# Mixture-of-experts stage on one Trainium2 core: TensorE issues the next expert's input products between the current expert's output products

## Chip, cores and metric

The kernel runs on one core of one Trainium2 chip. The metric is device time in microseconds (us), taken as the median of several runs; lower is better.

## What is computed

The program is one decoder layer: a state-space scan, a dynamic time warping alignment of a context sequence, and at the end a mixture of experts. Only the last part is touched. There are 4096 tokens of width 256 and 64 experts; each token goes to its two best experts and the two results are added with softmax weights. For the rows x of one expert:

```
h  = silu(x @ w0[e]) * (x @ w1[e])     # 256 -> 512, twice
o  = h @ wo[e]                         # 512 -> 256
out[token] += weight[token, e] * o
```

All of it is float32. One expert has three weight arrays of 512 KB each.

## The kernel before

The function `experts` holds the stage. The experts are ranked by how many rows they have, and 63 of them are written out one after another (index `k`); what is left over runs in a small loop at the end. The list `TURN` alternates a **wide** expert (even `k`, up to 220 rows, later 154 to 134) and a **narrow** one (odd `k`, up to 128 rows). The hidden width of 512 is cut into `FC` = 4 parts of 128, index `m`.

What is done for one expert, with the line of the profile and the engine:

- GpSimd gathers the rows with an indirect DMA into `mo_xg` (L1894, one transfer for a narrow expert, two for a wide one; a ring of `XR` = 4 buffers). SyncE loads the three weight arrays (L1826; a ring of `WRING` = 4 slots). A slot is loaded again when all output products of its last expert are done: `sp.wait_ge(down_mm, ...)`.
- TensorE turns the rows (L1946, `turn`: transposes into the single PSUM buffer `mo_xt_ps`), and VectorE copies them to `mo_xt` (L2057, two buffers).
- For each part `m`, TensorE computes the input products (`up`, L1960, eight matmul instructions into the PSUM bank `mo_h` of that part), ScalarE takes the silu (L2034), VectorE multiplies (L2063, `product`, into `mo_inter`), and TensorE adds the part's output product.
- The output product of a narrow expert (`down`, L1966) gives the rows as they are wanted, in `mo_o_ps`. That of a wide one (`down_wide`, L1974) gives them transposed in `mo_ot_ps`; ScalarE copies that to `mo_ot` (L2044) and TensorE turns it back into `mo_o_ps` (`back`, L1985).
- VectorE copies the result to `mo_o` (L2074, `take_out`), and GpSimd scatters it to DRAM (L1901), again one transfer for a narrow expert and two for a wide one.

Each engine runs its instructions in the order in which they are written, and waits on semaphores. TensorE's order for one expert is: input products of parts 0 and 1; the turning back of the wide expert before it; input products of part 2; output product 0; input products of part 3; output product 1; turning the rows of the next expert; output products 2 and 3.

GpSimd's list is a plain loop: for each `k`, first `gather(k + 4)`, then `scatter(k)`, and `scatter(k)` waits for `take_out(k)`. So the gather of expert `k + 5` stands behind the scatter of expert `k` in GpSimd's queue.

Of the kernel before, what the change touches and what calls it, by code (L numbers as in the profile page):

```python
# [6 lines left out]
ACT = mybir.ActivationFunctionType  # L7
# [13 lines left out]
FC = F // P  # L21
# [17 lines left out]
WRING = 4  # L39
RANKS = E - 1  # L40
# [1788 lines left out]
def experts(K):  # L1829


    nc, sem = K.nc, K.sem
    with ExitStack() as c:
# [7 lines left out]
        ot = sb("mo_ot", [P, DC, 2 * P])  # L1841
# [5 lines left out]
        ot_ps = ps("mo_ot_ps", [P, DC, 2 * P])  # L1847
        o_ps = [ps(f"mo_o_ps{u}", [P, 2, D]) for u in range(2)]
        o_out = [sem(f"mo_o_out{u}") for u in range(XR)]
        turned, xt_ok, up_mm, silu_ok, inter_ok, down_mm, ot_ok, back_mm, o_ok, indices = (  # L1850
            sem("mo_" + x) for x in ("turned", "xt_ok", "up", "silu_ok", "inter_ok", "down", "ot_ok", "back", "o_ok",
                                     "indices"))
# [84 lines left out]
        @block.tensor  # L1937
        def _(pe):

            def turn(k, slot, x_at, n, two):  # L1940
                pe.wait_ge(x_in[slot], x_at)
                pe.wait_ge(xt_ok, k)
                parts = [(0, P), (1, n - P)] if two else [(0, n)]
                for a, rows in parts:
                    for c_ in range(DC):
                        m = nc.tensor.transpose(xt_ps[:, c_, a * P:a * P + rows],  # L1946
                                                xg[slot][0:rows, a, c_ * P:(c_ + 1) * P], K.ident[0:rows, 0:rows])
                m.then_inc(turned, 1)

            def turn_static(k):  # L1950
                turn(k, k % XR, moved(k), room[k], wide[k])

            def up(k, r, u, m, n):
                if m == 0:
                    pe.wait_ge(xt_ok, k + 1)
                if not isinstance(k, int) or k >= 1:
                    pe.wait_ge(inter_ok, k * FC + (m + 1 - FC))
                for i in range(2):
                    for c_ in range(DC):
                        ins = nc.tensor.matmul(h_ps[m][:, i, 0:n], K.w[r][i][:, c_, m * P:(m + 1) * P],  # L1960
                                               xt[u][:, c_, 0:n], start=(c_ == 0), stop=(c_ == DC - 1))
                ins.then_inc(up_mm, 1)

            def down(k, r, m, n):
                pe.wait_ge(inter_ok, k * FC + (m + 1))
                nc.tensor.matmul(o_ps[k % 2 if isinstance(k, int) else RANKS % 2][0:n, 0, :], inter[m][:, 0:n],  # L1966
                                 K.w[r][2][:, m, :], start=(m == 0), stop=(m == FC - 1)).then_inc(down_mm, 1)

            def down_wide(k, r, m, n):
                pe.wait_ge(inter_ok, k * FC + (m + 1))  # L1970
                if m == 0 and backs(k) > 1:
                    pe.wait_ge(ot_ok, backs(k) - 1)
                for c_ in range(DC):
                    ins = nc.tensor.matmul(ot_ps[:, c_, 0:n], K.w[r][2][:, m, c_ * P:(c_ + 1) * P],  # L1974
                                           inter[m][:, 0:n], start=(m == 0 and c_ == 0),
                                           stop=(m == FC - 1 and c_ == DC - 1))
                ins.then_inc(down_mm, 1)

            def back(k):
                pe.wait_ge(ot_ok, backs(k))  # L1980
                if k >= 2:
                    pe.wait_ge(o_ok, k - 1)
                for a, _, n in tiles(k):
                    for c_ in range(DC):
                        m = nc.tensor.transpose(o_ps[k % 2][0:n, a, c_ * P:(c_ + 1) * P],  # L1985
                                                ot[:, c_, a * P:a * P + n], K.ident[:, :])
                m.then_inc(back_mm, 1)

            turn_static(0)
            for k in range(RANKS):  # L1990
                r, n = k % WRING, room[k]
                pe.wait_ge(K.w_in[r], (k // WRING + 1) * 48)
                go_down = down_wide if wide[k] else down
                up(k, r, k % 2, 0, n)
                up(k, r, k % 2, 1, n)
                if k >= 1 and wide[k - 1]:
                    back(k - 1)
                up(k, r, k % 2, 2, n)
                if not wide[k] and k >= 2:
                    pe.wait_ge(o_ok, k - 1)  # L2000
                go_down(k, r, 0, n)
                up(k, r, k % 2, 3, n)
                go_down(k, r, 1, n)
                if k + 1 < RANKS:
                    turn_static(k + 1)
                go_down(k, r, 2, n)
                go_down(k, r, 3, n)
                if k == RANKS - WRING + 1:
                    pe.wait_ge(down_mm, k * FC)
                    pe.sem_inc(done, 1)  # L2010
            back(RANKS - 1)
            n = late_count(pe)
            r = RANKS % WRING
            with pe.Fori(0, n) as g:
                k = g + RANKS
                turn(k, LAST, g * 16 + (moved_by(LAST) + 16), P, False)
                pe.wait_ge(K.w_in[r], g * 48 + (RANKS // WRING + 1) * 48)
                settle(pe)
                for m in range(FC):
                    up(k, r, RANKS % 2, m, P)  # L2020
                pe.wait_ge(o_ok, k)
                for m in range(FC):
                    down(k, r, m, P)
                pe.wait_ge(down_mm, k * FC + FC)
                pe.sem_inc(done, 1)

        @block.scalar
        def _(act):

            def activate(k, m, n):  # L2030
                act.wait_ge(up_mm, k * FC + (m + 1))
                if not isinstance(k, int) or k >= 1:
                    act.wait_ge(inter_ok, k * FC + (m + 1 - FC))
                nc.scalar.activation(silu[m][:, 0:n], h_ps[m][:, 0, 0:n], ACT.Silu).then_inc(silu_ok, 1)  # L2034

            nc.scalar.preload_act_table(ACT.Silu)
            for k in range(RANKS):
                for m in range(FC):
                    activate(k, m, room[k])
                if wide[k]:  # L2040
                    act.wait_ge(down_mm, k * FC + FC)
                    if backs(k) > 1:
                        act.wait_ge(back_mm, backs(k) - 1)
                    nc.scalar.activation(ot[:, :, 0:room[k]], ot_ps[:, :, 0:room[k]], ACT.Copy).then_inc(ot_ok, 1)  # L2044
            n = late_count(act)
            with act.Fori(0, n) as g:
                for m in range(FC):
                    activate(g + RANKS, m, P)

        @block.vector  # L2050
        def _(dve):

            def take_turned(k, u, n):
                dve.wait_ge(turned, k + 1)
                if not isinstance(k, int) or k >= 2:
                    dve.wait_ge(up_mm, k * FC + (FC - 2 * FC))
                nc.vector.tensor_copy(xt[u][:, :, 0:n], xt_ps[:, :, 0:n]).then_inc(xt_ok, 1)  # L2057

            def product(k, m, n):
                dve.wait_ge(silu_ok, k * FC + (m + 1))  # L2060
                if not isinstance(k, int) or k >= 1:
                    dve.wait_ge(down_mm, k * FC + (m + 1 - FC))
                nc.vector.tensor_tensor(inter[m][:, 0:n], silu[m][:, 0:n], h_ps[m][:, 1, 0:n],  # L2063
                                        ALU.mult).then_inc(inter_ok, 1)

            def take_out(k):
                if wide[k]:
                    dve.wait_ge(back_mm, backs(k))
                else:
                    dve.wait_ge(down_mm, k * FC + FC)  # L2070
                if k >= XR:
                    dve.wait_ge(o_out[k % XR], moved(k - XR))
                for a, _, n in tiles(k):
                    m = nc.vector.tensor_copy(o_sb[k % XR][0:n, a, :], o_ps[k % 2][0:n, a, :])  # L2074
                m.then_inc(o_ok, 1)

            take_turned(0, 0, room[0])
            for k in range(RANKS):
                for m in range(FC):
                    product(k, m, room[k])  # L2080
                    if m == 1 and k >= 1 and wide[k - 1]:
                        take_out(k - 1)
                if k + 1 < RANKS:
                    take_turned(k + 1, (k + 1) % 2, room[k + 1])
                if not wide[k]:
                    take_out(k)
            take_out(RANKS - 1)
            n = late_count(dve)
            with dve.Fori(0, n) as g:
                k = g + RANKS  # L2090
# [143 lines left out]
```

## Time and profile before

| what | value |
|---|---|
| median of 3 runs | 1372.87 us (1372.79 to 1372.97) |
| the profiled execution's own time | 1374.74 us |
| its span, first to last instruction | 1372.9 us |
| TensorE busy, matmul and weight load | 974.9 us and 893.1 us |
| VectorE, ScalarE, GpSimd busy | 905.2, 566.0 and 661.2 us |
| mean granted TensorE clock | 0.85 of full speed |
| HBM traffic | 165 GB/s over the span |

The shares over the whole span mix stages with different limits. The expert stage is the part in which TensorE is at nine tenths or more without a break; it begins shortly before 900 us and ends shortly after 1313 us. Rows further down give that stage alone. Times of rows are counted from the span's first instruction.

### The profile page before, as it was taken

The page shows a single profiled execution, that of the slowest core. Times are in us where ns is not written, and L with a number is a line of the kernel's source. Part 1 is how long each engine was busy: PE and PEld are TensorE (multiplying, and loading weights), DVE is VectorE, ACT ScalarE, POOL GpSimd, SP SyncE. Part 2 cuts the span into 40 slices and gives each one's busy share as a digit, 9 for nine tenths or more (in the row PEclk, how much of TensorE's full clock was granted, in tenths as well). Part 3 has the DMA queues.
Part 4 walks back from the last instruction along what each step waited for, and adds up shares of the span by engine and source line. Part 5 has one row for each costly group of instructions (what it writes and reads, how often), then busy time and mean ns, then how long its engine had stood idle before and what let it go on. Part 6 is the DMA issues. An engine that isn't in the chain of part 4 may idle for free. (4 is left out here: it accounts for less than half of the span.)

```text
span 1372.9 us, 20200 instructions
## 1 busy us (share of the span) xinstructions
PE 974.9 (71%) x6497; PEld 893.1 (65%) x6497; DVE 905.2 (66%) x2056; ACT 566.0 (41%) x1252; POOL 661.2 (48%) x605
## 2 busy tenths in 40 slices
PE   3667778787777865277600388389999999999940
PEld 1556767676676764266500277289999999999940
DVE  1999999999999991288898788323333333333318
ACT  3668687877778673244300166011222222222200
POOL 5886877878786851100010057534444444544410
PEclk8799999999999997555555599589999999999975
DMA  7544546465555632012304011288888899899819
GB/s 208 179 140 149 159 140 191 141 183 154 169 171 156 187 94 45 17 31 39 54 33 122 8 55 55 62 270 273 272 280 275 278 291 299 292 307 303 268 62 346
DMA packets 171160, 231.98 MB, mean 169 GB/s; under 512 B 42172, under 2 KB 95788, under 8 KB 170352
## 3 DMA queue, kind: packets, MB, share of 16 engines
q1 hardware_dynamic: 152924, 207.06, 49.2%
q0 software_dynamic: 11280, 19.06, 4.2%
q10 hardware_dynamic: 6852, 4.57, 1.1%
q8 instruction: 52, 0.85, 0.3%
q14 instruction: 52, 0.43, 0.1%
HBM read 202.78 MB, written 23.65 MB: 165 GB/s over the span
## 5 line engine op out<-in xcount | busy, mean ns | idle before, releaser
L856 PE MATMUL st_y_ps<-ident,st_hc 128*128 128x128 f32 x2048 | 277.3, 294 | 114.4 <-DVE st_hc L499 114.4
L856 PEld LDWEIGHTS st_y_ps<-ident,st_hc 128*128 128x128 f32 x2048 | 259.6, 206 | 136.0 <-DVE st_hc L499 135.3
L381 POOL TENSOR_TENSOR st_u<-st_dx,codes 128x1024 f32<-128x1024 f32 x128 | 298.8, 2357 | 37.9 <-DVE st_h L491 37.4
L491 DVE TENSOR_TENSOR_SCAN st_h<-st_da,st_u 128x512 f32<-128x512 f32 x256 | 298.5, 1210 | 9.6 <-POOL st_u L381 9.6
L1960 PE MATMUL mo_h<-mo_xt,w 128*128 128x128 f32 (+17 forms) x2048 | 282.3, 289 | 1.9 <-DVE mo_xt L2057 1.9
L1960 PEld LDWEIGHTS mo_h<-mo_xt,w 128*128 128x128 f32 x2048 | 271.8, 193 | 6.4 <-issue 2.5
L2063 DVE TENSOR_TENSOR mo_inter<-mo_silu,mo_h 128x128 f32<-128x128 f32 (+17 forms) x256 | 77.9, 304 | 250.5 <-ACT mo_silu L2034 247.1
L622 ACT ACTIVATE st_da<-st_delta,st_a_neg 128x510 f32<-128x510 f32 x256 | 171.5, 685 | 66.5 <-DVE st_h L491 59.8
L1901 POOL DMA_INDIRECT outs<-mo_o,choice x95 | 93.4, 983 | 207.2 <-DVE mo_o L2074 193.7
L2034 ACT ACTIVATE mo_silu<-mo_h 128x128 f32<-128x128 f32 (+17 forms) x256 | 74.4, 291 | 286.7 <-PE mo_h L1960 286.7
L499 DVE TENSOR_TENSOR st_hc<-st_h,st_cps 128x1024 f32<-128x1024 f32 x128 | 153.6, 1201 | 0.0
L1091 PE MATMUL wv_e<-wv_r,wv_shift 128*128 128x1 f32 x274 | 75.9, 348 | 59.6 <-DVE wv_r L1029 59.1
L1091 PEld LDWEIGHTS wv_e<-wv_r,wv_shift 128*128 128x128 f32 x274 | 68.5, 312 | 67.3 <-issue 65.7
L1894 POOL DMA_INDIRECT mo_xg<-xn,table x93 | 90.0, 968 | 34.6 <-issue 28.1
L629 ACT ACTIVATE st_cps<-codes 128x512 f32<-128x512 f32 x128 | 76.6, 599 | 40.1 <-DVE st_hc L499 39.8
L1974 PE MATMUL mo_ot_ps<-mo_inter,wo 128*128 128x190 f32 (+16 forms) x512 | 84.7, 298 | 0.0
L1406 POOL DMA_INDIRECT bucket<-ex_row,ex_slot x64 | 62.1, 970 | 41.0 <-DVE ex_slot L1576 21.7
L1966 PE MATMUL mo_o_ps<-wo,mo_inter 128*128 128x256 f32 x256 | 73.9, 392 | 0.0
L1974 PEld LDWEIGHTS mo_ot_ps<-mo_inter,wo 128*128 128x128 f32 x512 | 73.6, 190 | 0.0
L1081 ACT ACTIVATE wv_r<-wv_e,wv_edge_big 128x1 f32<-128x1 f32 x137 | 35.8, 261 | 64.6 <-PE wv_e L1091 64.6
L1158 POOL MEMSET tb_shift<- 128x128 f32 x1 | 0.2, 205 | 110.7 <-POOLq L918 110.7
L1693 ACT ACTIVATE ex_apart<-ex_col,ex_mid 128x256 f32<-128x256 f32 x32 | 14.3, 499 | 95.0 <-DVE ex_mid L1471 95.0
(301 smaller groups left out, 1330.1 us busy)
## 6 DMA issues: line engine op xcount, KB each, us to landing
codes<-bc SPq DMA_DIRECT2D x256, 256.0 KB, 4.0
w<-in_L_ffn_w_dram SPq DMA_DIRECT2D x128, 512.0 KB, 5.4
wo<-in_L_ffn_wo_dram SPq DMA_DIRECT2D x64, 512.0 KB, 7.3
co_got<-outs SPq DMA_DIRECT2D x16, 512.0 KB, 6.2
x<-in_x_dram SPq DMA_DIRECT2D x8, 512.0 KB, 8.9
st_cx<-in_ctx_dram SPq DMA_DIRECT2D x8, 512.0 KB, 4.1
dist<-st_dd SPq DMA_DIRECT2D x8, 512.0 KB, 5.0
codes<-wv_code SPq DMA_DIRECT2D x32, 128.0 KB, 3.4
```

What stands on the lines that cost most here:

```text
L381: nc.gpsimd.tensor_tensor(u_sb[k % URING][:, :, :], dx[p % 2][:, :, :], over_chunks(b_sb[k % BRING]), ALU.mult).then_inc(u_ok, 1)
L491: nc.vector.tensor_tensor_scan(h_sb[k % HRING][:, dh, :], da_ps[dh][:, :], u_sb[k % URING][:, dh, :], 0.0, ALU.mult, ALU.add).then_inc(h_o ...
L499: nc.vector.tensor_tensor(hc_sb[k % RING][:, :, :], h_sb[k % HRING][:, :, :], over_chunks(c_ps[k % 2][:, :]), ALU.mult).then_inc(hc_ok, 1)
L622: nc.scalar.activation(by_batch(da_ps[dh][:, :]), by_batch(delta[p % 2][:, dh, :]), ACT.Exp, scale=a_neg[:, dh, n:n + 1]).then_inc(da_ok, 1)
L629: nc.scalar.activation(c_ps[k % 2][:, :], c_sb[k % CRING], ACT.Copy).then_inc(c_ok, 1)
L856: m = nc.tensor.matmul(y_ps[t // 2][:, t % 2, dh * P:(dh + 1) * P], hc_sb[k % RING][:, dh, t * P:(t + 1) * P], K.ident[:, :], start=False, ...
L1091: nc.tensor.matmul(e_ps[t % 4][:, 0:1], K.shift[:, :], r[:, t + 1, SW:SW + 1], start=True, stop=True).then_inc(e_mm, 1)
L1894: nc.gpsimd.indirect_dma_start(xg[k % XR][0:n, a, :], None, K.xn_dram[:, :], bass.IndirectOffsetOnAxis(ap=K.table[0:n, at:at + 1], axis=0) ...
L1901: nc.gpsimd.indirect_dma_start(K.outs_dram[:, :], bass.IndirectOffsetOnAxis(ap=K.choice[0:n, at:at + 1], axis=0), o_sb[k % XR][0:n, a, :], ...
L1960: ins = nc.tensor.matmul(h_ps[m][:, i, 0:n], K.w[r][i][:, c_, m * P:(m + 1) * P], xt[u][:, c_, 0:n], start=(c_ == 0), stop=(c_ == DC - 1))
L1974: ins = nc.tensor.matmul(ot_ps[:, c_, 0:n], K.w[r][2][:, m, c_ * P:(c_ + 1) * P], inter[m][:, 0:n], start=(m == 0 and c_ == 0), stop=(m == ...
L2063: nc.vector.tensor_tensor(inter[m][:, 0:n], silu[m][:, 0:n], h_ps[m][:, 1, 0:n], ALU.mult).then_inc(inter_ok, 1)
```

## The change

TensorE's list is written as a pipeline one expert deep. Step `k` now holds, for each part `m`, the input products of expert `k + 1` and then the output product of expert `k`. The rows of expert `k + 2` are turned behind part 0, and the wide expert `k - 1` is turned back behind part 2. ScalarE's copy of a wide expert's transposed outputs is written two experts later in its list, VectorE's copies of turned rows and results are moved to match, and the signal that lets the leftover loop's weights load waits for all output products of its step. GpSimd's and SyncE's lists are not edited. The diff, cut to its core:

```diff
+            def down_of(k, m):
+                if not wide[k] and m == 0 and k >= 2:
+                    pe.wait_ge(o_ok, k - 1)
+                (down_wide if wide[k] else down)(k, k % WRING, m, room[k])
+
             turn_static(0)
-            for k in range(RANKS):
-                r, n = k % WRING, room[k]
-                pe.wait_ge(K.w_in[r], (k // WRING + 1) * 48)
...
-                if k + 1 < RANKS:
-                    turn_static(k + 1)
-                go_down(k, r, 2, n)
-                go_down(k, r, 3, n)
+            for k in range(-1, RANKS):
+                after = k + 1
+                if after < RANKS:
+                    pe.wait_ge(K.w_in[after % WRING], (after // WRING + 1) * 48)
+                for m in range(FC):
+                    if after < RANKS:
+                        up(after, after % WRING, after % 2, m, room[after])
+                    if k >= 0:
+                        down_of(k, m)
+                    if m == 0 and after + 1 < RANKS:
+                        turn_static(after + 1)
+                    if m == 2 and k >= 1 and wide[k - 1]:
+                        back(k - 1)
                 if k == RANKS - WRING + 1:
-                    pe.wait_ge(down_mm, k * FC)
+                    pe.wait_ge(down_mm, k * FC + FC)
                     pe.sem_inc(done, 1)
-            back(RANKS - 1)
+            if wide[RANKS - 1]:
+                back(RANKS - 1)
...
+            for k in range(RANKS + 2):
+                if k >= 2 and wide[k - 2]:
+                    take_transposed(k - 2)
+                if k < RANKS:
+                    for m in range(FC):
+                        activate(k, m, room[k])
...
-            for k in range(RANKS):
+            for k in range(-1, RANKS + 1):
+                after = k + 1
+                if k >= 1 and not wide[k - 1]:
+                    take_out(k - 1)
                 for m in range(FC):
-                    product(k, m, room[k])
-                    if m == 1 and k >= 1 and wide[k - 1]:
+                    if after < RANKS:
+                        product(after, m, room[after])
+                    if m == 0 and after + 1 < RANKS:
+                        take_turned(after + 1, (after + 1) % 2, room[after + 1])
+                    if m == 2 and k >= 1 and wide[k - 1]:
                         take_out(k - 1)
-                if k + 1 < RANKS:
-                    take_turned(k + 1, (k + 1) % 2, room[k + 1])
-                if not wide[k]:
-                    take_out(k)
-            take_out(RANKS - 1)
```

**TensorE, before.** The narrow expert 13 (weight slot 1) from the turning back of the wide expert 12 on; the digit behind a name is the buffer, so `mo_xg2` are the rows of expert 14.

```order
L1985 MATMUL mo_o_ps0<-ident,mo_ot 128x128 x2
L1985 MATMUL mo_o_ps0<-ident,mo_ot 50x128 x2
L1960 MATMUL mo_h2<-mo_xt1,w0_1 128x128 x2
L1960 MATMUL mo_h2<-mo_xt1,w1_1 128x128 x2
L1966 MATMUL mo_o_ps1<-wo_1,mo_inter0 128x256
L1960 MATMUL mo_h3<-mo_xt1,w0_1 128x128 x2
L1960 MATMUL mo_h3<-mo_xt1,w1_1 128x128 x2
L1966 MATMUL mo_o_ps1<-wo_1,mo_inter1 128x256
L1946 MATMUL mo_xt_ps<-ident,mo_xg2 128x128 x2
L1946 MATMUL mo_xt_ps<-ident,mo_xg2 128x50 x2
L1966 MATMUL mo_o_ps1<-wo_1,mo_inter2 128x256
L1966 MATMUL mo_o_ps1<-wo_1,mo_inter3 128x256
```

The wide expert 12 is turned back in the first half of the expert that follows it, and the rows of expert 14 are turned at the end of expert 13.

**TensorE, of the change.** The step that holds the output products of the same expert 13 (`wo_1`); `w0_2` and `w1_2` are expert 14's weights.

```order
L1960 MATMUL mo_h0<-mo_xt0,w0_2 128x178 x2
L1960 MATMUL mo_h0<-mo_xt0,w1_2 128x178 x2
L1966 MATMUL mo_o_ps1<-wo_1,mo_inter0 128x256
L1946 MATMUL mo_xt_ps<-ident,mo_xg3 128x128 x2
L1960 MATMUL mo_h1<-mo_xt0,w0_2 128x178 x2
L1960 MATMUL mo_h1<-mo_xt0,w1_2 128x178 x2
L1966 MATMUL mo_o_ps1<-wo_1,mo_inter1 128x256
L1960 MATMUL mo_h2<-mo_xt0,w0_2 128x178 x2
L1960 MATMUL mo_h2<-mo_xt0,w1_2 128x178 x2
L1966 MATMUL mo_o_ps1<-wo_1,mo_inter2 128x256
L1985 MATMUL mo_o_ps0<-ident,mo_ot 128x128 x2
L1985 MATMUL mo_o_ps0<-ident,mo_ot 50x128 x2
```

The rows turned here are those of expert 15 (`mo_xg3`), and the turning back of expert 12 now follows the step's third output product.

**GpSimd.** Its list stands the same before and after the change; the rows around the scatter of expert 12 (`mo_o0`, two transfers) are these.

```order
L1894 DMA mo_xg0<-xn,table 128x256
L1894 DMA mo_xg0<-xn,table 50x256
L1901 DMA outs<-mo_o0,choice 40960x256 x2
L1894 DMA mo_xg1<-xn,table 128x256
L1901 DMA outs<-mo_o1,choice 40960x256
```

What moved is only TensorE's and VectorE's place for the work on either side: here the gather into `mo_xg1` (expert 17) stands behind expert 12's two scatters, in both kernels.

## Rows read from the trace of the kernel before

**Rows 1.** Busy time by engine, 1100 to 1120 us, clock, DMA share, GB/s.

```profile
core 0: us, PE busy (x) PEld busy (x) DVE busy (x) ACT busy (x) POOL busy (x), PEclk, DMA share, GB/s
1100.00:1120.00 20.00, 20.00 (x157) 19.35 (x157) 6.66 (x20) 4.52 (x15) 6.99 (x9) 1.00 0.94 299
```

**Rows 2.** Timeline, start and duration: TensorE over one wide and narrow pair.

```profile
1278.30 0.60 PE L1985 MATMUL mo_o_ps<-ident,mo_ot 128*128 128x128 f32 x4
1278.74 1.06 PE L1960 MATMUL mo_h<-mo_xt,w 128*128 128x128 f32 x8
...
1280.95 0.60 PE L1966 MATMUL mo_o_ps<-wo,mo_inter 128*128 128x256 f32 x2
1281.39 0.60 PE L1946 MATMUL mo_xt_ps<-ident,mo_xg 128*128 128x128 f32 x4
1281.92 1.13 PE L1966 MATMUL mo_o_ps<-wo,mo_inter 128*128 128x256 f32 x4
1282.88 2.94 PE L1960 MATMUL mo_h<-mo_xt,w 128*128 128x136 f32 x24
1285.66 0.63 PE L1974 MATMUL mo_ot_ps<-mo_inter,wo 128*128 128x136 f32 x4
...
1287.52 0.38 PE L1946 MATMUL mo_xt_ps<-ident,mo_xg 128*128 128x128 f32 x2
1287.73 1.09 PE L1974 MATMUL mo_ot_ps<-mo_inter,wo 128*128 128x136 f32 x8
1288.66 1.95 PE L1960 MATMUL mo_h<-mo_xt,w 128*128 128x128 f32 x16
1290.45 0.60 PE L1985 MATMUL mo_o_ps<-ident,mo_ot 128*128 128x128 f32 x4
```

**Rows 3.** Timeline: a wide expert of 154 rows on TensorE.

```profile
1095.76 3.30 PE L1960 MATMUL mo_h<-mo_xt,w 128*128 128x154 f32 x24
1098.90 0.69 PE L1974 MATMUL mo_ot_ps<-mo_inter,wo 128*128 128x154 f32 x4
```

**Rows 4.** Timeline: one turning back, the scatters it releases, the gather behind.

```profile
1010.91 0.60 PE L1985 MATMUL mo_o_ps<-ident,mo_ot 128*128 128x128 f32 x4
...
1012.65 1.01 POOL L1901 DMA_INDIRECT outs<-mo_o,choice  x1 [6.50 <-DVE mo_o L2074]
...
1015.20 0.99 POOL L1894 DMA_INDIRECT mo_xg<-xn,table  x1 [0.30 <-issue]
```

**Rows 5.** Timeline: issues of weights, a scatter and a gather.

```profile
1185.30 0.89 SPq L1826 DMA_DIRECT2D w<-in_L_ffn_w_dram  x2
1185.32 0.98 POOL L1901 DMA_INDIRECT outs<-mo_o,choice  x1 [0.30 <-DVE mo_o L2074]
...
1187.89 0.90 POOL L1894 DMA_INDIRECT mo_xg<-xn,table  x1 [0.31 <-issue]
```

**Rows 6.** DMA issues to landing (last number, us): 1185.3, 1187.8, 1221.3, stage (two), 898.

```profile
outs<-mo_o,choice POOLq DMA_INDIRECT x1, 5.9
...
mo_xg<-xn,table POOLq DMA_INDIRECT x1, 5.4
...
mo_xg<-xn,table POOLq DMA_INDIRECT x1, 2.9
...
wo<-in_L_ffn_wo_dram SPq DMA_DIRECT2D x56, 512.0 KB, 7.3
mo_xg<-xn,table POOLq DMA_INDIRECT x84, 5.7
...
mo_xg<-xn,table POOLq DMA_INDIRECT x2, 6.8
```

**Rows 7.** Timeline: SyncE's first weight issue after the narrow expert of rows 2.

```profile
1283.81 0.89 SPq L1826 DMA_DIRECT2D w<-in_L_ffn_w_dram  x2
```

**Rows 8.** Timeline: the stage's first gather of its own, first input products.

```profile
897.06 0.97 POOL L1894 DMA_INDIRECT mo_xg<-xn,table  x1 [6.50 <-POOLq L1295]
898.36 7.08 PE L1960 MATMUL mo_h<-mo_xt,w 128*128 128x220 f32 x24 [0.80 <-DVE mo_xt L2057]
```

More of the change, by code:

```diff
@@ L1987, in back @@
                 m.then_inc(back_mm, 1)
+            def down_of(k, m):
+                if not wide[k] and m == 0 and k >= 2:
+                    pe.wait_ge(o_ok, k - 1)
+                (down_wide if wide[k] else down)(k, k % WRING, m, room[k])
             turn_static(0)
-            for k in range(RANKS):
-                r, n = k % WRING, room[k]
-                pe.wait_ge(K.w_in[r], (k // WRING + 1) * 48)
[L1993 to L2003, printed above, removed]
-                if k + 1 < RANKS:
-                    turn_static(k + 1)
-                go_down(k, r, 2, n)
-                go_down(k, r, 3, n)
+            for k in range(-1, RANKS):
[11 more added lines that the diff above has]
+                        back(k - 1)
                 if k == RANKS - WRING + 1:
-                    pe.wait_ge(down_mm, k * FC)
+                    pe.wait_ge(down_mm, k * FC + FC)
                     pe.sem_inc(done, 1)
-            back(RANKS - 1)
+            if wide[RANKS - 1]:
+                back(RANKS - 1)
             n = late_count(pe)
@@ L2036, in _, with take_transposed @@
             nc.scalar.preload_act_table(ACT.Silu)
-            for k in range(RANKS):
[L2038 to L2044, printed above, removed]
+            def take_transposed(k):
+                act.wait_ge(down_mm, k * FC + FC)
+                if backs(k) > 1:
+                    act.wait_ge(back_mm, backs(k) - 1)
+                nc.scalar.activation(ot[:, :, 0:room[k]], ot_ps[:, :, 0:room[k]], ACT.Copy).then_inc(ot_ok, 1)
+            for k in range(RANKS + 2):
[4 more added lines that the diff above has]
+                        activate(k, m, room[k])
             n = late_count(act)
@@ L2077, in _ @@
             take_turned(0, 0, room[0])
-            for k in range(RANKS):
+            for k in range(-1, RANKS + 1):
+                after = k + 1
+                if k >= 1 and not wide[k - 1]:
+                    take_out(k - 1)
                 for m in range(FC):
-                    product(k, m, room[k])
-                    if m == 1 and k >= 1 and wide[k - 1]:
-                        take_out(k - 1)
-                if k + 1 < RANKS:
-                    take_turned(k + 1, (k + 1) % 2, room[k + 1])
-                if not wide[k]:
-                    take_out(k)
-            take_out(RANKS - 1)
+                    if after < RANKS:
[3 more added lines that the diff above has]
+                    if m == 2 and k >= 1 and wide[k - 1]:
+                        take_out(k - 1)
             n = late_count(dve)
```

## The prediction

> **What bounds the kernel now.** I read the busy times by stretch first. In the expert stage TensorE is busy 20.00 of 20 us at the granted clock of 1.00, the upper of its two levels (2.4 GHz), and weight loads alone fill 19.35, while VectorE stands at 6.66 and ScalarE at 4.52 [rows 1]. A busy figure can hide waits, so next comes the timeline of TensorE for one wide and narrow pair, to be read by start times, not by durations: 24 instructions of 136 columns start within 1285.66 - 1282.88 = 2.78 us, 16 of 128 columns within 1290.45 - 1288.66 = 1.79 us [rows 2]. That is 116 and 112 ns for each. At 154 columns it is 3.14 us over 24, 131 ns [rows 3], so a column costs (131 - 116) / 18 = 0.83 ns, and 136 columns at that rate are 113 of the 116 ns: the instructions follow each other at the rate of their columns. So nothing waits: silu, product and copies are hidden already, although they stand between an expert's own two products. The stage is bound by TensorE's stream, and an order that hides more latency finds none to hide. What it can do is lengthen other roads. The DMA share is 0.94 in the same stretch [rows 1], so these are worth a look.
>
> **The change part by part.** TensorE issues the same instructions; their number and sizes are equal, so the pair of rows 2 still costs 1290.45 - 1278.30 = 12.15 us of stream. The price of each piece, from the starts in [rows 2], at 136 columns: turning a wide result back 0.44; eight narrow input products 1.79 / 2 = 0.895; one narrow output product 0.44; turning wide rows 0.53, with 0.08 more in the output products behind (0.96 for two against 0.88); part of the wide input products 2.78 / 3 = 0.93; part of the wide output products 0.93 / 2 = 0.465; turning narrow rows 0.21.
>
> *PSUM and the product.* Input products of part m now overwrite the bank that the product of the expert before has read a whole step ago, and an output product uses a product of the step before. Both gain some 5 us of slack. Nothing waited there, so this earns 0. ScalarE's copy and VectorE's copies change places beside work that fills a third of these engines: 0.
>
> *The weights.* A slot is freed when the output products of step k end, and is wanted by the input products of k + 4, which now run in step k + 3. Its load had three steps of time and has two: 12.15 us. The first issue comes 0.93 us after the end of the output products (1283.81 against 1282.88) [rows 2, 7], the third some 1.0 us later (two issues take 0.89 [rows 7]), and the last array lands 7.3 us after that [rows 6]: 9.2 us. Slack of 2.9 us covers it; I take 0. If the cover went, each microsecond over would cost one microsecond in each of some 60 steps.
>
> *The rows.* Here two moves add up. The turning back of a wide expert k, and with it its copy and its scatters, comes a step later, after part 2. The turning of rows comes earlier: those of k + 5 are wanted in step k + 3, behind its part 0, not at the end of expert k + 4. GpSimd's list is as before, so the gather of k + 5 stays queued behind the scatters of k. For a narrow expert k + 5 the time between has shrunk most. From the start of the turning back in step k + 1 to the wanted turning in step k + 3 TensorE now has: 0.44 for the turning back, 0.93 + 0.44 for part 3, then step k + 2 with 4 x 0.895 narrow input products, 4 x 0.465 wide output products and 0.61 for turning wide rows, together 6.05, then part 0 of step k + 3 with 0.93 + 0.44. That makes 9.23 us at 136 columns [rows 2]. At 154 columns a part of input products is (1098.90 - 1095.76) / 3 = 1.05 and one of output products half of it [rows 3], and the same sum gives 9.68; so 0.025 us a column.
>
> Against it stands the road over GpSimd: 1.74 us from the start of turning back to the first scatter (VectorE's copy lies in it), 2.55 from there to the gather behind two scatters [rows 4], then the gather's landing. The trace before does not show this gather at its new place, so its landing is bounded. In the old order it is issued 4.29 us after the turning back, which itself comes 1.79 - 0.93 = 0.86 us after the weights' issue: 5.15 us behind the weights, and it lands in 2.9 us [rows 2, 4, 6, 7]. In the new order the weights follow the end of step k + 1, that is 1.81 + 0.93 = 2.74 us after the start of turning back, and the gather 4.29 after it: 1.55 us behind the weights. Transfers issued 0.02 and 2.59 us behind weights took 5.9 and 5.4 us [rows 5, 6]; the median of all 84 gathers in the stage is 5.7 [rows 6]. I take 5.7, between the two neighbours; far bounds are 2.9 and the 6.8 of the stage's start [rows 6]. The road is then 1.74 + 2.55 + 5.7 = 9.99 us.
>
> So TensorE waits 9.99 - 9.23 = 0.76 us for each pair at 136 columns, and 0.025 us less for each column more, down to nothing at 166. The kernel's table has two wide experts each of 136, 138, ... 148, then 154, 160 and 166 rows: 2 x (0.76 + 0.71 + 0.66 + 0.61 + 0.56 + 0.51 + 0.46 + 0.31 + 0.16 + 0.01) = 9.5 us. The two of 134 come too late to have a gather behind them. Nothing absorbs such a wait: every later TensorE instruction is queued behind it, and the next turning back, which starts the next gather, too, so it comes again in each pair. The wide experts' gathers are issued behind a narrow result, ready at the end of a step, and keep a few microseconds.
>
> The Trainium skill (DMA: Bandwidth & Descriptors, Anatomy of one DMA) puts such a transfer at about 2.0 us and its bytes over 436 GB/s, which for 128 rows of 1 KB is an estimate of 2.3 us, and by it the gather would be early. The trace agrees where the transfer is alone (2.9 us) and not behind weights (5.4 to 5.9 us) [rows 6].
>
> *The start.* Turning expert 1's rows now stands behind part 0 of expert 0, which ends about 898.36 + 7.08 / 3 = 900.7 us. Their gather is issued at 897.06 [rows 8]; with 2.9 to 5.9 us it lands between 900.0 and 903.0, so the wait is 0 to 2.2 us. I take 1.0.
>
> *The end.* The wait for all output products at the signal for the leftover loop costs about one drained matmul: eight narrow input products are busy 1.06 us and start within 0.90 [rows 2], so 0.2 us. The leftover weights then start later against the work that remains, by the input products now already done; they land 9.2 us after the step's end against one more step (6 us), the last output products (1.86) and what comes before the loop's own products, a turning back and a turning among it. I take 0, at most 1.4.
>
> **Sum.** 9.5 + 1.0 + 0.2 = 10.7 us. Made against the profiled execution this is a span of 1372.9 + 10.7 = 1383.6 us and an own time of 1374.74 + 10.7 = 1385.4; that execution lies 1.9 us over the median of the runs, so I add to the median: 1372.87 + 10.7 = **1383.6 us**, slower by 0.8%. With landings of 5.4 and 5.9 us the sum of waits is 4.4 and 13.6, so this case reaches from 1378 to 1389.
>
> **Rivals.**
> - *The gathers are in time.* If they land in 5.0 us or less, few pairs wait, and 1.2 us remain: 1374.1 us, no change that can be told. For it: the 2.9 us of a quiet moment, and TensorE's waits themselves would let weights drain earlier. Against: both neighbours at this distance from the weights.
> - *The gathers are much later.* A second scatter now stands close before the weights, in the same queue as the gather. At 6.8 us each wait grows by 1.1, and the widths down from 190 join: 9.5 + 20 x 1.1 + 2 x (0.96 + 0.81 + 0.66 + 0.51) + 0.3 = 37.7, so 1411.8 us with the rest. For it: the two at the stage's start. Against: only there were three experts' weights queued together.
> - *Faster.* Turning wide rows costs 0.53 + 0.08 where the two full transposes alone cost 0.21 [rows 2]. If the other 0.40 were a wait on the old order and not the price of a short last tile, 30 pairs would give back 12.0 us: 1372.87 + 1.2 - 12.0 = 1362.1 us, and it decides as soon as more than half of it goes. Against: the stream before and behind shows no wait.
> - *The weights are late* once a load takes over 12.15 us from the end of its step; at 1 us over it would be 60 us. The 9.2 us speak against it.
>
> **How the numbers follow.** Gathers late as computed 0.62; in time 0.20; much later, or weights late, 0.12; faster 0.06. About 0.2% (2.7 us) is what a measurement of this kernel can tell from no change. So faster 0.06, same 0.20, slower 0.74. The range takes in the case without waits and goes halfway to the long one: 1373 to 1399 leaves out some 0.14.
>
> **What the profile after would show.** TensorE idle just before the turning of narrow rows, put down to the gather, by some 0.5 to 0.8 us in each pair, growing as the experts get narrower, and none before 160 rows; gathers of narrow experts landing in 5 to 6 us where they took 3; none of TensorE's waits on weights. I am wrong if TensorE stays at 20.00 of 20 throughout, if the waits stand at the weights, or if the pair of rows 2 gets shorter than 12.15 us.

## The result and the profile after

The changed kernel took **1393.42 us** in the median of 8 runs (1387.72 to 1397.08), the kernel before 1372.92 us (8 runs, 1371.30 to 1376.01). The ratio of the times is 1.0142, with a 95% interval of 1.0123 to 1.0161: slower by 1.4%. The forecast was 1383.6 us in a range of 1373 to 1399.

The profiled execution of the changed kernel has an own time of 1387.56 us, the lowest of its runs, and a span of 1385.7 us, 12.8 over the one of before. That difference mixes three things, so the stage is measured by itself, from the first input product to the last turning back: 1327.76 - 893.87 = 433.9 us, where before it was 1313.28 - 898.36 = 414.9. So the stage is **19.0 us** longer. Against that stand 4.5 us by which code that was not edited reached the stage earlier in this execution (898.36 - 893.87), and 1.6 us behind it that come from the granted clock (last section): 19.0 - 4.5 - 1.6 = 12.9. The medians differ by 20.5 us, near the stage's own 19.0. In every profile of this study the stage begins at the lower clock (granted 0.50, 1.2 GHz) and is at the upper one 2.8 to 5.7 us later, so differences of under a microsecond between the stages of two profiles are not read as an effect.

Busy times by stretch come first; the columns are those of [rows 1]. TensorE no longer quite fills the stretch of [rows 1], and of the 20 us from 1216 on it fills less than 19. The granted clock is 1.00 in both stretches, the upper level (2.4 GHz), so this is waiting.

```profile
1100.00:1120.00 20.00, 19.89 (x154) 18.80 (x153) 6.98 (x21) 3.86 (x13) 10.42 (x11) 1.00 0.81 263
1216.00:1236.00 20.00, 18.69 (x144) 17.26 (x143) 6.67 (x20) 3.94 (x13) 6.60 (x7) 1.00 0.91 295
```

The list of waits (engine, tile and line, what ended the wait: us in total, times, longest) says for what. Of these rows the trace of before has none.

```profile
PEld mo_xt_ps L1946 <- DMA mo_xg<-xn,table: 23.3, 28, 1.9
...
PE mo_xt_ps L1946 <- DMA mo_xg<-xn,table: 12.5, 20, 1.5
```

TensorE waits for gathered rows, at the turning and nowhere else; there is no row for weights. These totals are not the price: idle time is counted from a matmul's end, which the profile models, and weight loads start 0.1 to 0.2 us ahead of their matmuls in this trace, so part of PEld's idle time costs nothing. The price is therefore taken from starts. The timeline of TensorE and its weight loads (PEld), at the stage's start and over a pair of the widths of [rows 2], in order of time:

```profile
893.87 3.27 PE L1960 MATMUL mo_h<-mo_xt,w 128*128 128x220 f32 x8 [0.80 <-DVE mo_xt L2062]
...
897.14 0.29 PEld L1946 LDWEIGHTS mo_xt_ps<-ident,mo_xg 128*128 128x128 f32 x2 [0.60 <-DMA mo_xg<-xn,table]
...
1183.91 0.20 PEld L1946 LDWEIGHTS mo_xt_ps<-ident,mo_xg 16*128 16x128 f32 x2 [0.17 <-issue]
...
1286.10 0.60 PE L1985 MATMUL mo_o_ps<-ident,mo_ot 128*128 128x128 f32 x4
...
1294.88 0.59 PE L1966 MATMUL mo_o_ps<-wo,mo_inter 128*128 128x256 f32 x2
1295.99 0.44 PE L1946 MATMUL mo_xt_ps<-ident,mo_xg 128*128 128x128 f32 x2 [0.52 <-DMA mo_xg<-xn,table]
1296.27 1.09 PE L1960 MATMUL mo_h<-mo_xt,w 128*128 128x136 f32 x8
...
1298.98 0.49 PE L1985 MATMUL mo_o_ps<-ident,mo_ot 128*128 128x128 f32 x3
```

From turning back to turning back the pair takes 1298.98 - 1286.10 = 12.88 us, where [rows 2] have 12.15: 0.73 more. An output product's two instructions need 0.44, so the turning could have started at 1294.88 + 0.44 = 1295.32; it started at 1295.99, a wait of 0.67. The other 0.06 stands behind it: the turning takes 1296.27 - 1295.99 = 0.28 instead of 0.21 [rows 2]. That is so after each of these waits (0.27 to 0.28); a likely reason, not tried alone, is that the transposes' weight loads then start with the transposes instead of ahead of them.

Added up by starts in this way, 25 turnings of narrow rows wait for 16.8 us in all (0.11 to 1.71 each), and 25 x 0.06 = 1.5 us come on top. With 0.4 at the start of the stage that is 18.7 us, and with 0.5 for one more wait near its end ("The fence", below) 19.2, against the 19.0 measured. The Trainium skill (TensorE: Matmul & The Clock Gate, Step-by-step: what each phase is for) says that TensorE pulls weight loads ahead while the matmuls themselves stay in program order. The trace agrees: the input products of 1296.27 needed none of the late rows and stood behind the turning all the same.

Why the rows are late shows in the queues of GpSimd and SyncE behind the turning back at 1286.10:

```profile
1287.76 1.02 POOL L1901 DMA_INDIRECT outs<-mo_o,choice  x1 [5.63 <-DVE mo_o L2079]
1288.81 0.93 SPq L1826 DMA_DIRECT2D w<-in_L_ffn_w_dram  x2
1289.09 0.88 POOL L1901 DMA_INDIRECT outs<-mo_o,choice  x1 [0.30 <-issue]
...
1290.28 0.99 POOL L1894 DMA_INDIRECT mo_xg<-xn,table  x1 [0.31 <-issue]
```

The first scatter comes 1.66 us after the turning back, the gather 2.52 later, and so 1290.28 - 1288.81 = 1.47 us behind the weights. Last, the DMA view: what the hardware queue (q1, the weights) and the software queue (q0, GpSimd's) moved in 1290.3 to 1293, in 1293 to 1294.5 and in 1294.5 to 1296 (packets, MB, share of the 16 engines), and from issue to landing this gather and the one issued at 1184.56:

```profile
q1 hardware_dynamic: 454, 0.90, 90.3%
...
q1 hardware_dynamic: 483, 0.55, 102.2%
q0 software_dynamic: 32, 0.01, 2.7%
...
q0 software_dynamic: 159, 0.40, 72.3%
q1 hardware_dynamic: 135, 0.12, 32.5%
...
mo_xg<-xn,table POOLq DMA_INDIRECT x1, 5.7
...
mo_xg<-xn,table POOLq DMA_INDIRECT x1, 6.9
```

For four microseconds GpSimd's queue moves next to nothing; its transfers go through once the weights are nearly out. It is so in the other pairs too: from 1.5 to 5.5 us after the first issue of each of the 28 loads with a narrow gather close behind GpSimd's queue moves 0.01 to 0.07 MB and the weights' 1.1 to 1.4. So the gather's landing is better counted from the weights than from its own issue: 24 narrow gathers issued 1.2 to 1.6 us behind a load land in 6.11 us in the mean (5.50 to 6.91; a 25th, the last, in 4.92), 7.5 us after the load's first issue, while these loads themselves land after 7.8 us in the mean. Pair by pair the two differ: the gather lands up to 2.0 us before its load and up to 0.7 behind it. The Trainium skill (DMA: Bandwidth & Descriptors, Queues, rings and completion order) has each DMA engine take turns, packet by packet, between the queues that have work. By that the gather would get its turns from the start; the rows above differ from it, and the measurement decides.

### The profile page after: what moved, and what is told of

It reads as the page before. It is cut to its first block and busy times, and to the rows that moved or that the text cites. A ratio compares the mean times of both kernels' runs of the same rounds, so it can differ in the third digit from the quotient of the medians.

```text
span 1385.7 us, 20200 instructions
## 1 busy us (share of the span) xinstructions
PE 979.7 (71%) x6497; PEld 886.1 (64%) x6497; DVE 904.6 (65%) x2056; ACT 565.6 (41%) x1252; POOL 661.2 (48%) x605
## 5 line engine op out<-in xcount | busy, mean ns | idle before, releaser
L1960 PE MATMUL mo_h<-mo_xt,w 128*128 128x128 f32 (+17 forms) x2048 | 298.7, 289 | 2.1 <-DVE mo_xt L2062 1.8
L1960 PEld LDWEIGHTS mo_h<-mo_xt,w 128*128 128x128 f32 x2048 | 275.3, 192 | 7.7 <-issue 2.7
L1974 PE MATMUL mo_ot_ps<-mo_inter,wo 128*128 128x190 f32 (+16 forms) x512 | 89.8, 299 | 0.0
```

## Experiments

Theory Q: the time is lost to GpSimd's queue, where the gather of expert `k + 5` stands behind the scatters of expert `k`, which now come a step later, and to the long landing that follows from there. Rivals: the turning comes too early, whatever the queue does; the weights are late; or the pipelined order itself costs or gives something. Ratios are to the kernel before on the same chip, which had 1372.37 us beside gather first, back first, back last and quarter weights, and 1372.34 beside the other three (21 runs each).

**Gather first.** In GpSimd's list alone, the gather is put ahead of the scatter:

```diff
-            for k in range(1, XR):
+            for k in range(1, XR + 1):
                 gather(k)
             for k in range(RANKS):
-                if k + XR < RANKS:
-                    gather(k + XR)
-                if k + XR == RANKS:
+                if k + XR + 1 < RANKS:
+                    gather(k + XR + 1)
+                if k + XR + 1 == RANKS:
```

> The changed kernel with one edit on GpSimd: the gather of expert k + 5 is put ahead of the scatter of expert k instead of behind it. Theory Q (TensorE waits because the narrow gather is queued behind the wide expert's scatters): the gather leaves a step or more earlier, the 16.8 us of waits before the turning of narrow rows vanish, and the time falls from 1393 to 1373 to 1376 us. Rival D (the gathers are late because the DMA engines are too full in this order, wherever they are queued): waits stay above 10 us, time 1385 us or more. Rival W (the lost step of weight lead): time stays at 1390 or more, with waits on weights.

1370.67 us (11 runs), ratio 0.9993 (0.9980 to 1.0005). The whole loss is gone with TensorE's list as changed. TensorE is full again (columns as in [rows 1]):

```profile
1100.00:1120.00 20.00, 20.00 (x155) 19.19 (x154) 5.90 (x19) 4.61 (x15) 8.10 (x9) 1.00 0.92 298
```

and behind the stage's start only one group of its waits at the turning stays:

```profile
PEld mo_xt_ps L1946 <- issue: 5.8, 31, 0.8
```

The stage takes 415.2 us, before 414.9. So theory Q holds, and the pipelined order alone is worth nothing that can be measured here.

**Back first, turn third.** Two other ways to give the road its time, each one line in TensorE's list and the matching one in VectorE's: the wide result turned back behind part 0 instead of part 2,

```diff
-                    if m == 2 and k >= 1 and wide[k - 1]:
+                    if m == 0 and k >= 1 and wide[k - 1]:
                         back(k - 1)
```

> The changed kernel, the wide expert turned back (and its result copied) behind part 0 of the next step instead of behind part 2; GpSimd's list as it was. Theory Q: scatters and gather leave two parts, about 2.7 us, earlier, more than the longest wait of 1.7 us, so the waits go to under 2 us in all and the time to 1373 to 1377 us. Rivals D and W: no such gain, 1388 us or more.

and the rows turned behind part 2 instead of part 0.

```diff
-                    if m == 0 and after + 1 < RANKS:
+                    if m == 2 and after + 1 < RANKS:
                         turn_static(after + 1)
```

> The changed kernel with the rows turned behind part 2 of a step instead of part 0 (turning back stays behind part 2, GpSimd's list as in the change). Theory Q: the rows are wanted two parts, about 2.7 us, later, more than the longest wait of 1.7 us, so the waits go to under 2 us and the time to 1370 to 1375 us; the copy to the next step's rows then has one part, 1.4 us, which covers its 0.4 to 0.6 us. If instead the copy comes late, TensorE waits for it at each step's start and the time stays above 1385 us.

Back first gave 1372.03 us, ratio 0.9997 (0.9985 to 1.0009); turn third 1371.19 us, ratio 0.9983 (0.9970 to 0.9996). Their stages take 414.8 and 414.6 us, and behind the stage's start (where PEld still idles 0.6 us in back first) no turning of narrow rows waits for a gather. So it is neither the place of the one edit nor of the other, but the two moves together against the same list of GpSimd.

**Back last.** The opposite: the wide result turned back behind part 3, again with the matching line for VectorE, so that the road has less time.

```diff
-                    if m == 2 and k >= 1 and wide[k - 1]:
+                    if m == 3 and k >= 1 and wide[k - 1]:
                         back(k - 1)
```

> The changed kernel, the wide expert turned back behind part 3 instead of part 2: the suspected cost made larger. Theory Q: the road starts about 1.4 us later for each of 29 gathers; as the gather then leaves later behind the weights it may land some 0.5 to 0.8 us faster, so each wait grows by 0.6 to 1.4 us and the time goes to 1408 to 1432 us. Rivals D and W: within 4 us of the changed kernel, 1390 to 1398 us.

1401.40 us (4 runs, 1397.19 to 1406.14), ratio 1.0216 (1.0186 to 1.0247): slower again, by the same waits,

```profile
PEld mo_xt_ps L1946 <- DMA mo_xg<-xn,table: 31.2, 28, 2.2
...
PE mo_xt_ps L1946 <- DMA mo_xg<-xn,table: 19.8, 24, 1.8
```

but by less than expected. The road has 1.4 us less in each pair, and the stage grows by only 7.3 us over the changed kernel's (441.2). The narrow gathers are now issued 3.3 us behind the weights and land in a mean of 4.83 us (4.05 to 6.17): most of the later issue is given back, as the weights' end lies where it lay. The expectation had allowed 0.5 to 0.8 us for this; it was 1.3, and so the time stayed below the 1408 to 1432 us expected.

**Quarter weights.** Is the landing long because of the weights, or because of the two scatters ahead of the gather in its own queue? From the fifth expert on only the first quarter of each weight array's columns is loaded. The outputs for these experts are then not the reference's; every other instruction stays.

```diff
+        n = dram.shape[2] // part
+        sp.dma_start(w[:, :, 0:n], one(dram)[:, :, 0:n]).then_inc(K.w_in[r], 16)
...
-                load_weights(K, sp, expert_at(K, sp, k), k % WRING)
+                load_weights(K, sp, expert_at(K, sp, k), k % WRING, 4)
```

> The changed kernel, but from the fifth expert on only the first quarter of each weight array's columns is loaded (the rest of a slot keeps an earlier expert's weights, so the outputs are not the reference's). Order and instruction counts are the same. Theory Q with landings stretched by weights: narrow gathers land in 3 to 4 us instead of about 6, the waits vanish, 1372 to 1376 us. If the landing is long because of the two scatters ahead in the same queue, it stays at 5.5 to 6.5 us and so do waits of about 15 us, 1388 us or more.

One run, 1369.41 us. The queue and the distance to the weights are as in the changed kernel, and the narrow gathers land in a mean of 3.28 us (2.79 to 4.24); behind the stage's start no turning waits for them. From issue to landing, over 925 to 1290 us:

```profile
wo<-in_L_ffn_wo_dram SPq DMA_DIRECT2D x56, 128.0 KB, 2.4
...
mo_xg<-xn,table POOLq DMA_INDIRECT x84, 2.8
```

So it is the weights: the two scatters still stand ahead of the gather. They set when it is issued, the weights how long it takes from there. From 1.5 to 5.5 us after a load's first issue GpSimd's queue now moves 0.30 MB in the mean, where it was 0.03.

**Full tiles.** The rival "faster" of the prediction asked whether the 0.40 us that a short last tile costs is a wait or a price. Here the second tile of a wide expert is turned as 128 full rows, its unused rows cleared once, on top of gather first (cut; GpSimd's list also waits once for the clearing, ahead of the stage):

```diff
+                for u in (0, 2):
+                    nc.gpsimd.memset(K.xg[u][:, 1, :], 0.0).then_inc(constant, 1)
...
-                parts = [(0, P), (1, n - P)] if two else [(0, n)]
+                parts = [(0, P), (1, P)] if two else [(0, n)]
```

> The changed kernel with the gather ahead of the scatter, and the second tile of a wide expert's rows turned as a full tile of 128 rows (two buffers cleared once beforehand; the columns behind the expert's own rows are not copied on). Theory P (the short last tile has a price on TensorE because the weight loads on either side of it are not hidden, about 0.2 to 0.25 us a pair after paying for the longer transposes): 30 pairs give 5 to 7 us, 1364 to 1368 us. Rival (the time before and behind the short tile is a wait on order, already gone with the gather): no change, 1370 to 1373 us.

and the same edit alone in the kernel before:

> The kernel before with the same full tiles and nothing else. Theory P: 5 to 7 us less than before, 1366 to 1368 us, some 1 us over the pipelined form. Rival: no change, 1371 to 1374 us; if the pipelined order were worth something of its own, e6 would lie 3 us or more below this one.

Gather first with full tiles gave 1367.07 us (6 runs), ratio 0.9945 (0.9926 to 0.9964); the kernel before with full tiles 1366.26 us (10 runs), ratio 0.9956 (0.9938 to 0.9974). Both are faster than either kernel of this study, and not told apart from each other: once more the pipelined order adds nothing that can be told. In the kernel before with full tiles the pair of [rows 2] reads

```profile
1271.47 0.60 PE L1988 MATMUL mo_o_ps<-ident,mo_ot 128*128 128x128 f32 x4
...
1274.56 0.60 PE L1949 MATMUL mo_xt_ps<-ident,mo_xg 128*128 128x128 f32 x4
1275.00 1.03 PE L1969 MATMUL mo_o_ps<-wo,mo_inter 128*128 128x256 f32 x4
...
1283.43 0.60 PE L1988 MATMUL mo_o_ps<-ident,mo_ot 128*128 128x128 f32 x4
```

so it takes 1283.43 - 1271.47 = 11.96 us instead of 12.15, and turning wide rows takes 0.44 where it took 0.53 with 0.08 more behind it. In the list of its waits the group that gather first still had, 31 times, is down to one:

```profile
PEld mo_xt_ps L1949 <- issue: 0.8, 1, 0.8
```

That group was the 0.17 us of PEld ahead of the short tile's weight load, as in the row at 1183.91 above, once in each of 30 wide experts: (5.8 - 0.8) / 30 = 0.17. So about half of the 0.40 (12.15 - 11.96 = 0.19) is a price of the short tile, and the stage is 6.0 us shorter (408.9 against 414.9); another order does not give it back, as gather first still pays it. The other half is what the second tile's two full transposes cost themselves.

## Why the prediction was right and where it was wrong

*Nothing to gain.* This held. The stream was full, and the three kernels that keep the pipelined order without its waits stand at 0.9983 to 0.9997. PSUM's slack, the copies and the places of VectorE's work cost nothing that is seen.

*The weights.* They cost nothing, as forecast: TensorE has no wait on them. The leftover loop's are there too when its products begin.

*The road over GpSimd.* It was right in place and mechanism: TensorE idle at the turning of narrow rows, put down to the gather, with the times of the road as computed: 1.66 + 2.52 us to the issue for the forecast's 1.74 + 2.55, and 1.47 us behind the weights for its 1.55. The pair at 136 columns waits 0.67 us, forecast 0.76; that it comes so near is partly luck, as its gather landed in just the 5.7 us assumed and most took longer. Gather first shows that the queue's order is the cause, quarter weights that the landing is the weights' doing.

*The size of the waits: the step that failed.* The forecast cost was 10.7 us and the medians differ by 20.5. The measured time lies outside the 1378 to 1389 us that the prediction gave its own case; the stated range holds it because it goes halfway to the rival "much later". The sum of waits was put at 9.5 us and came to 16.8. The term behind it is the landing, taken as 5.7 us "between the two neighbours", single transfers of 5.9 and 5.4 us [rows 6], the first of them a scatter; the mean of narrow gathers in the changed kernel is 6.1. The same sum with the road as it came out, 1.66 + 2.52 + 0.04 (landing to turning) + 6.09 = 10.31 us against 9.23, gives 1.08 us at 136 columns and 0.025 less for each more, down to nothing at 179: 2 x (1.08 + 1.03 + 0.98 + 0.93 + 0.88 + 0.83 + 0.78 + 0.63 + 0.48 + 0.33 + 0.18 + 0.03) = 16.3 us. So 0.4 us of landing make 6.8 of the 7.3 us that this term was short: each tenth counts in every pair and brings in wider experts. The mean is right for the sum and not for each pair: it gives 1.08 us where the pair above waits 0.67. The 1.5 us by which a turning takes longer after a wait had no term at all. (The prediction's sum at 154 columns is 9.70, not 9.68, which takes 0.2 us off its 9.5.) What the medians show beyond the stage's 19.0 us, 1.5 us, stays open.

And the trace of before held the number. The weights of [rows 7] go out at 1283.81; GpSimd's list of that kernel has a gather 1.34 us behind them,

```profile
1285.15 0.97 POOL L1894 DMA_INDIRECT mo_xg<-xn,table  x1 [0.30 <-issue]
```

and it lands in

```profile
mo_xg<-xn,table POOLq DMA_INDIRECT x1, 6.1
```

It is the first gather of a wide expert, and 23 of these lie 1.2 to 1.6 us behind a load, with 5.50 to 6.39 us and a mean of 6.09. The prediction looked for the narrow gather that moves and said that the trace does not show it at its new place; a gather of the same size at about that distance was there in nearly every pair. Even the two rows that the prediction had on gathers pointed there, read from the weights' issue: 2.59 + 5.4 = 8.0 and 5.15 + 2.9 = 8.05 us are nearly one instant, and a gather at 1.55 us that lands then takes 6.4. Nor was the transfer of 2.9 us alone, as the prediction says: it was issued at 1221.31, 5.1 us behind the load of 1216.19, and in the microsecond that followed the weights' queue still moved 0.31 MB.

*Growing as the experts get narrower, none before 160 rows.* Wrong in detail. Experts from 172 rows up wait 1.4 us in all (forecast 0), 166 to 154 rows 3.5, 148 to 136 rows 11.9. But the last pairs wait 0.4 to 0.9 us and some before them 1.3 to 1.7, as the landings of narrow gathers lie between 4.92 and 6.91 us, 2.0 us apart, while the time that is there for the road changes by 1.1 us between 136 and 178 rows. Four of them, five pairs apart (issued at 977.38, 1047.43, 1116.63 and 1184.56), have 6.7 to 6.9; why is open.

*The start.* Forecast 1.0 us within 0 to 2.2; by the starts it is 0.4 (the 0.60 of PEld at 897.14 above, less its cover).

*The fence.* Forecast 0.2 us, for the wait for all output products at the signal for the leftover loop. The list of waits shows it once, near the end of the stage, and that of before has no such row:

```profile
PE mo_h L1960 <- PE mo_ot_ps L1974: 0.3, 1, 0.3
```

By starts, the input products come 1319.39 - 1318.46 = 0.93 us after the output product there, where 0.46 is usual: 0.5 us, twice the forecast.

*The rivals.* "Much later" had the right direction with 37.7 us of waits at 6.8; only single gathers came to that, and the sum of waits was less than half. "In time" fell with the first waits. "Faster" was tried by full tiles: the short tile's 0.17 is a price.

## What to carry to other kernels

Where an order is pipelined, follow the engines whose lists were not edited: here one queue holds a producer's scatter ahead of a consumer's gather, and moving both ends towards each other left the road too short. A transfer that shares the DMA engines with a big load should be timed from that load's issue, and its duration read from all transfers at the same distance, whatever they carry, before a mean of two is taken. And a deeper pipeline earned nothing here, where starts already follow each other at the rate of their columns; a price that repeats in each pair, as the short tile's, is the better place to look.

## Seen on the way

GpSimd's transfers all but stand still while a 1.5 MB load is in flight: 6.1 us from issue to landing at 1.4 us behind it, 4.8 at 3.3 us, 3.3 us with a quarter of the load. Whether the queue, the bytes or the packets' sizes do this wasn't tried; their number is not it, as the quarter loads moved as many packets (60032 on the weights' queue over 925 to 1290 us, 59933 in the kernel before).

Turning a wide expert's rows with a short second tile (8 rows in the pair shown) costs 0.19 us more than with two tiles of 128 rows; in all 30 such turnings the short tile's weight load starts 0.17 us late.

Behind the stage the leftover loop starts with short pieces and gaps on TensorE, 1.3 to 1.4 us busy in 3.4 in both profiles. In that of before the granted clock of the stretch that follows is 0.57, most of it at the lower level, and 32 input products were busy for 5.46 us; in that of after it stayed at 1.00, the upper level, and they took 3.83. The two rows are of before and of after, in the columns of [rows 1]:

```profile
1316.00:1320.00 4.00, 4.00 (x21) 4.00 (x22) 0.29 (x1) 0.56 (x2) 1.86 (x2) 0.57 0.21 67
```

```profile
1330.40:1334.00 3.60, 3.56 (x32) 3.57 (x33) 0.69 (x3) 0.83 (x3) 1.89 (x3) 1.00 0.19 59
```

That is the 1.6 us set aside at the top. All other kernels of this study were profiled with the higher clock there, the kernel before with full tiles among them, so it isn't the change's doing.
